# The last query block's maximum subtracted by GpSimd instead of ScalarE, GpSimd's other work spread over the heads

### What does this kernel compute?

```python
h = _layernorm(x, axis=-1) * (1 + ca) + sa
qkv = h @ Wqkv + bqkv                                  # 16 heads of 8 channels
att = jnp.einsum('bhqd,bhkd->bhqk', q, k) * scale + bias      # bias: causal, one per head
att = jax.nn.softmax(att, axis=-1)
y = jnp.einsum('bhqk,bhkd->bhqd', att, v)
x = x + ga * (y @ Wproj + bproj)
h = _layernorm(x, axis=-1) * (1 + cb) + sb
x = x + gb * ffn(h)
```

### Which lines change?

The shift moves from ScalarE to GpSimd, as a tensor_scalar with the maximum subtracted, so that VectorE's negation of the maximum (L967) goes away; it waits for the bias instruction of block 3 alone. GpSimd's order within a batch, before two powers, a division, eight splitting steps and a division in one row, each held only by its inputs, is now laid between the shifts: a division behind the shift of head 3, a power behind that of head 4, two splitting steps behind each of the shifts 9 to 12, a power behind the splitting steps of h = 10, a division behind the shift of head 13. The semaphore `pool_waits_passed` is only counted up.

```diff
--- before.py
+++ after.py
@@ -123,7 +123,6 @@
         biased = sb("biased", [P, 2, CAUSAL])
         rowmax = sb("rowmax", [P, 2, NQ], bf16)
         last_max = sb("last_max", [P, 2, 1])
-        neg_max = sb("neg_max", [P, 2, 1])
 
 
         vaug = sb("vaug", [P, NQ, H, W])
@@ -305,7 +304,6 @@
         feat_ready = [[sem(f"{m}_feat_ready{s}") for m in "qk"] for s in range(2)]
         scores_ready = sem("scores_ready")
         scores_free = sem("scores_free")
-        max_ready = sem("max_ready")
         shifted = sem("shifted")
         turned_ready = sem("turned_ready")
         turned_free = sem("turned_free")
@@ -317,6 +315,7 @@
         misc_ready = sem("misc_ready")
         misc_used = sem("misc_used")
         waits_passed = sem("waits_passed")
+        pool_waits_passed = sem("pool_waits_passed")
         prep_step = sem("prep_step")
         norm_step = sem("norm_step")
         silu_col_made = sem("silu_col_made")
@@ -620,6 +619,14 @@
                 pool.wait_ge(newton_step, n0 + 2)
                 pool.tensor_tensor(yT[:, pair, :], yT[:, pair, :], den[:, :], ALU.mult).then_inc(y_divided, 1)
 
+            def shift(b, h):
+
+                u, s = b * 16 + h, h % 2
+                pool.wait_ge(scores_free, u * 3 + 4)
+                pool.sem_inc(pool_waits_passed)
+                last = biased[:, s, OFF[NQ - 1]:CAUSAL]
+                pool.tensor_scalar(last, last, last_max[:, s, :], None, ALU.subtract).then_inc(shifted, 1)
+
             def power(b, var, out, ready, done):
                 pool.wait_ge(ready, b + 1)
                 pool.tensor_tensor(out[:, :], var[:, :], neg_half[:, :], ALU.pow).then_inc(done, 1)
@@ -641,17 +648,25 @@
             def batch(b, post, prep):
 
                 job = {j: first_job(b) + n for n, j in enumerate(jobs(post, prep))}
-                if prep:
-                    power(b + 1, var_eps, rstd, var_ready, rstd_ready)
-                if post:
-                    divide(b - 1, 1)
-                for n in range(8):
-                    if n == 2 and post:
+                for h in range(H):
+                    if h < H - 1:
+                        shift(b, h + 1)
+                    elif prep:
+                        shift(b + 1, 0)
+                    if h == 2 and post:
+                        divide(b - 1, 1)
+                    if h == 3 and prep:
+                        power(b + 1, var_eps, rstd, var_ready, rstd_ready)
+                    if h in (8, 9, 10, 11) and prep:
+                        n = 2 * (h - 8)
+                        for m in (n, n + 1):
+                            split_step(b + 1, job["q" if m < 4 else "k"] - m // 4, m)
+                    if h == 10 and post:
                         power(b - 1, var_eps2, rstd2, var2_ready, rstd2_ready)
-                    if prep:
-                        split_step(b + 1, job["q" if n < 4 else "k"] - n // 4, n)
-                divide(b, 0)
-
+                    if h == 12:
+                        divide(b, 0)
+
+            shift(0, 0)
             batch(0, False, True)
             pool.dma_start(sorted_d.rearrange("(t p) c -> p t c", p=P),
                            empty_row[:, :].unsqueeze(1).to_broadcast([P, SORTED, ROW])).then_inc(rows_zeroed, 16)
@@ -703,13 +718,6 @@
                     c0, n = (h % 8) * CAUSAL + 4 * P * k, BANK_COLS[k]
                     act.activation(probs[:, c0:c0 + n], turned_bank[k][:, 0:n], ACT.Exp).then_inc(turned_free, 1)
 
-            def shift(b, h):
-
-                u, s = b * 16 + h, h % 2
-                act.wait_ge(max_ready, u + 1)
-                last = biased[:, s, OFF[NQ - 1]:CAUSAL]
-                act.activation(last, last, ACT.Identity, bias=neg_max[:, s, :]).then_inc(shifted, 1)
-
             def y_copy(b, pair):
                 act.wait_ge(av_done, b * 4 + 2 * pair + 2 + 2)
                 act.activation(yT[:, pair, :], y_bank[:, :], ACT.Copy).then_inc(y_copied, 1)
@@ -754,10 +762,6 @@
                 job = {j: first_job(b) + n for n, j in enumerate(jobs(post, prep))}
                 for h in range(H):
                     exps(b, h)
-                    if h < H - 1:
-                        shift(b, h + 1)
-                    elif prep:
-                        shift(b + 1, 0)
                     if h == 0 and post:
                         y_copy(b - 1, 1)
                     if h == 8:
@@ -810,7 +814,6 @@
                 if j in (3, 4):
                     take_qk(j - 3, j - 2)
             act.wait_ge(hidden_used, 4 * STAGES)
-            shift(0, 0)
             batch(0, False, True)
             with act.Fori(1, B - 1) as b:
                 batch(b, True, True)
@@ -962,10 +965,6 @@
                         accum_out=rowmax[:, s, i:i + 1] if i < NQ - 1 else last_max[:, s, :])
                     if i != 1:
                         last.then_inc(scores_free, 1)
-                    if i == 2:
-                        dve.wait_ge(scores_free, u * 3 + 4)
-                        V.tensor_scalar(neg_max[:, s, :], last_max[:, s, :], -1.0, None, ALU.mult)\
-                         .then_inc(max_ready, 1)
 
             def make_silu_col(b):
                 V.tensor_copy(silu_col[:, :], siluT[:, ds(b, 1)].to_broadcast([P, P])).then_inc(silu_col_made, 1)
```

### What did one profiled run look like?

One profiled execution on the slowest core, in us unless ns is written; L12 is line 12 of the kernel. 1 busy time (PEld: TensorE's weight loads), 2 busy tenths in 40 slices (PEclk: granted clock), 3 DMA queues, 4 the chain that ended last, 5 costly groups with the idle time before them and its releaser, 6 DMA issues.

```text
span 853.8 us, 17883 instructions
## 1 busy us (share of the span) xinstructions
PE 677.7 (79%) x5275; PEld 427.6 (50%) x5276; DVE 517.4 (61%) x1970; ACT 433.0 (51%) x860; POOL 277.3 (32%) x326
## 2 busy tenths in 40 slices
PE   2846306996989989989989989989884799799980
PEld 0312104664665655655666666656553466455550
DVE  5655205554776777678667767756835597344445
ACT  5855004674666665766756746756631144233330
POOL 4223100252242242422512512512200067255553
PEclk9987656998999999999999999989965899899995
DMA  2899981046111011111110110111044276122216
GB/s 49 101 112 112 108 90 35 29 106 125 33 38 55 31 43 49 37 43 43 41 63 22 41 58 22 41 49 46 25 123 135 75 224 170 46 61 62 61 32 197
DMA packets 74418, 60.48 MB, mean 71 GB/s; under 512 B 13160, under 2 KB 66538, under 8 KB 74381
## 3 DMA queue, kind: packets, MB, share of 16 engines
q1 hardware_dynamic: 71036, 52.63, 29.2%
q0 software_dynamic: 3344, 7.39, 3.4%
HBM read 23.25 MB, written 14.72 MB: 44 GB/s over the span
## 4 chain that ended last, share of the span: by engine, by line
PE 48%; DVE 15%; DMA 13%; issue 10%; POOL 5%; ACT 5%; SPq 2%; DVEq 0%; ACTq 0%; POOLq 0%
PE turned_bank L1325 14%; DMA bias<-later 8%; PE score_bank L1309 7%; PE turned_bank L1498 6%; PE y_bank L1341 5%; POOL sorted_rows L673 4%; PE turned_bank L1328 4%; DVE later L921 3%; DMA bias<-biased 2%; DVE biased L959 2%; PE misc L1360 2%; PE misc L1290 2%; ACT probs L704 2%; SPq L417 2%; DVE later L1023 1%
## 5 line engine op out<-in xcount | busy, mean ns | idle before, releaser
L959 DVE CUSTOM_DVE_ANT_0 biased<-score_bank,bias 128x512 f32<-128x512 f32 (+3 forms) x512 | 227.7, 485 | 122.8 <-PE score_bank L1309 97.4
L704 ACT ACTIVATE probs<-turned_bank 128x512 f32<-128x512 f32 (+1 forms) x384 | 182.5, 524 | 112.7 <-PE turned_bank L1325 112.7
L1325 PE MATMUL turned_bank<-ident,biased 128*128 128x128 f32 x1280 | 234.1, 295 | 4.9 <-ACT biased L711 4.9
L1325 PEld LDWEIGHTS turned_bank<-ident,biased 128*128 128x128 f32 x1280 | 164.4, 148 | 43.6 <-issue 20.1
L1328 PE MATMUL turned_bank<-neg_ident,rowmax 128*128 128x128 bf16 x768 | 157.2, 227 | 0.0
L1309 PE MATMUL score_bank<-kf,qf 48*128 48x512 bf16 (+3 forms) x512 | 100.4, 309 | 63.3 <-DVE last_max L959 30.7
L711 ACT ACTIVATE biased<-biased,neg_max 128x512 f32<-128x512 f32 x128 | 92.5, 723 | 70.7 <-DVE neg_max L967 70.7
L1309 PEld LDWEIGHTS score_bank<-kf,qf 48*128 48x128 bf16 x512 | 38.9, 96 | 138.3 <-issue 45.2
L1498 PE MATMUL turned_bank<-bias 128*128 (+1 forms) x160 | 89.1, 639 | 9.9 <-issue 5.9
L625 POOL TENSOR_TENSOR rstd<-var_eps,neg_half 128x4 f32<-128x4 f32 x16 | 16.3, 1020 | 232.2 <-DVE var_eps L916 232.2
L1328 PEld LDWEIGHTS turned_bank<-neg_ident,rowmax 128*128 128x128 bf16 x768 | 87.8, 114 | 0.0
(11 more groups left out here) (191 smaller groups left out, 977.2 us busy)
## 6 DMA issues: line engine op xcount, KB each, us to landing
bias<-biased SPq DMA_DIRECT2D x11, 640.0 KB, 15.4
qf<-parts SPq DMA_DIRECT2D x192, 32.0 KB
kf<-parts SPq DMA_DIRECT2D x192, 32.0 KB
bias<-_L_ffn_gate_up_proj_dram SPq DMA_DIRECT2D x16, 256.0 KB
bias<-later SPq DMA_DIRECT2D x5, 640.0 KB, 15.7
sorted_rows<-empty_row POOLq DMA_DIRECT2D x1, 3096.0 KB, 22.6
bias<-sorted_rows SPq DMA_DIRECT2D x48, 64.5 KB
xt<-in_L_attn_x_dram SPq DMA_DIRECT2D x8, 256.0 KB, 3.0
```

The source lines that it names most:

```text
L704: act.activation(probs[:, c0:c0 + n], turned_bank[k][:, 0:n], ACT.Exp).then_inc(turned_free, 1)
L959: last = V.tensor_tensor_reduce(out=biased[:, s, OFF[i]:OFF[i] + n], in0=score_bank[k][:, c0:c0 + n], in1=bias_v[:, h, OFF[i]:OFF[i] + n], ...
L1325: last = mm(dst, biased[:, s, OFF[i] + j * P:OFF[i] + j * P + P], ident[:, :], is_transpose=True, start=True, stop=(i == NQ - 1))
```

### How long did it take before?

| | us |
|---|---|
| median of 3 runs | 853.61 (851.87 to 859.27) |
| profiled execution, its own time | 855.59 |
| its span | 853.8 |
| PE busy | 677.7 (79%) |
| VectorE busy | 517.4 (61%) |
| ScalarE busy | 433.0 (51%), of it the shift (L711) 92.5: 128 of 0.72 |
| GpSimd busy | 277.3 (32%) |
| splitting steps on GpSimd (L608), one input broadcast / two full inputs | 1.05 / 1.16 each |
| second layer norm on VectorE, us each: L921 128x128, L1023 and L1025 128x512 | 0.83, 1.33, 1.40 |
| first layer norm L921 128x128; residual L1005 128x512, us each | 0.34, 0.69 |

### What was predicted before the run?

PE was taken to bound most of a batch, VectorE and ScalarE heads 2 to 5 and 12. Sum: 853.6 - 9 (relief) - 9 (normalization) + 19 (stall at head 14) = 854.6, less 1 to 3 for heads 2 and 3: 853 us, range 837 to 869.

### Did it help?

Slower: a run takes 5.0% more time than it did.

The changed kernel takes 896.23 us (893.2 to 901.56), the kernel before beside it 856.44: ratio 1.0495, interval 1.0421 to 1.057. It is 5% slower, outside the predicted range.

The account below looks back on a forecast made before the run.

Parts of the forecast that it names:

- PE bounds the loop: Loop over heads: PE holds most of a batch, about 3 us a head; VectorE and ScalarE around heads 2 to 5 and 12.
- the stall at head 14: PE's turn of head 14: shift 14, queued behind the division, comes late; about 2.4 us a batch, 19 us in eight.
- The length of a shift: GpSimd: a shift taken at 1.04 us, like the subtraction with one broadcast input.
- the way to slower: GpSimd: tensor_scalar about 1.6 us, splits of heads 8 to 11 delay shifts, 1 to 2 us a batch; slower 0.30.
- VectorE's gates and normalization would hide most of the delay at head 4: Head 4: the division at head 2 delays shift 4 like shift 14, but VectorE's work hides most of it.
- a gain of 1.3 us a batch: VectorE's second normalization, no longer beside GpSimd's division: 1.3 us a batch, about 9 us in seven.
- the relief: ScalarE's shift (0.72 us a head) and VectorE's negation (about 0.07 us delay) removed: 7 to 10 us in the whole run.

### Why was the prediction wrong?

The forecast was 853 us, no change, from 837 to 869; measured were 896 us. The main cause is the queue on GpSimd. The shift of the next head (the subtraction of the maximum), which PE waits for in the middle of each turn, stands in program order behind whole divisions of 5 us and behind splitting steps, and PE stood idle 53.4 us for it. With nothing changed but each division cut into four instructions between four shifts, the kernel took 833.7 us instead of 896.2. The idle time costs a second time: PE's granted clock drops to 0.50 behind most of these waits, so that 32 values matmuls take 4.05 to 4.4 us instead of 2.36. Of the 38.6 us by which the profiled span grew, 18.0 are PE's busy time, for the same matmuls, and 20.6 its idle time.

- That PE bounds the loop was right. So was the place of the trouble in part: the stall at head 14 behind the second division was forecast at 2.4 us a batch, and that step of PE grew by 1.8 us in four of six batches (by 3.8 and 4.7 us in the two others).
- The length of a shift was the term that was mis-sized. The forecast took 1.04 us, from a subtraction with one broadcast input; the tensor_scalar with the maximum as a column takes 1.58 us. Written as a tensor_tensor with the maximum broadcast it does take 1.04 us, and the kernel then took 875.9 us: about 20 of the 40 us are this half microsecond, because it is paid several times in a row in a queue. But with the very length that was forecast the kernel was still 23 us above 853 and outside the range, so this term is not the whole error: head 4, head 12 and the clock, below, are the rest. The forecast had named a shift of 1.6 us as the way to slower and priced it at 867 us, which was 29 us short.
- The Trainium skill, GPSIMD Engine Reference, section 4.1 Engine selection, says that one-input elementwise operations run roughly at line rate there and two-input ones about twice as slow as on VectorE. For the first the measurement differs and decides: the tensor_scalar, with one tensor input and the maximum as a column, took 1.58 us for 512 columns, more than the two-input multiplications of the division with 1.28 us. The second agrees: a two-input instruction of that shape took 0.69 us on VectorE.
- That VectorE's gates and normalization would hide most of the delay at head 4 failed. PE was idle there for 2.81 us, the power behind the division came late and held VectorE's first normalization for 1.77 us of the same time, and the step from the scores of head 5 to those of head 6 grew from 5.95 to 9.50 us.
- Head 12 was forecast as a gain of 1.3 us a batch, by freeing the second normalization from the division. Its first four instructions did fall from 3.03 to 1.67 us. But with shifts of 1.58 us between two splitting steps each, the power came 2.00 us late and the shift of head 12 later still: PE idle for 2.26 us, the step of 7.05 us grown to 9.98. With the shift of 1.04 us the wait was 0.55 us and the step 6.57, a gain of 0.5 us a batch instead of 1.3.
- The clock was missing from the sum altogether. With PE's waits at heads 4 and 12 filled by transposes that nobody uses (and the one at head 14 in part), and the shifts no earlier, the clock in the loop went from 0.90 to 0.97, the values groups behind heads 4 and 12 were back at 2.36 us, and the kernel took 879.3 us: 15 us of the loss by the ratios, 17 by the medians, were the clock. With the shorter shift as well, and the wait of head 14 filled to its end, it took 866.1 us, inside the range that had been forecast without a clock; filled by a quarter, leaving 1.85 us idle, it gained nothing, 882.3 us.
- What the relief gave is not settled: the steps of a batch that have no new wait take 43.0 us instead of 45.2, but 1.4 of these 2.2 us lie right behind a long wait of PE, in which VectorE gets ahead, and no run separates them. But GpSimd's new order by itself, with the shift still on ScalarE, gave 844.2 us, 1.5% faster: the division at the top of a batch now runs ahead of the power, and is over when VectorE makes the gates, whose two long instructions take 0.41 and 0.32 us instead of 1.26 and 1.25. The forecast had no term for this. With the shifts between, the gates ran beside the division again (1.48 and 0.67 us).

What stays open: when an idle wait of PE brings the clock down and when it doesn't. Waits for the late shift are not alone in it. In the kernel before, PE waits 1.3 to 1.9 us for VectorE's maximum, behind the gates or behind the second normalization, and behind six of these waits between 240 and 620 us the clock falls, behind others not. A stretch behind the first of the six:

```profile
243.00:251.00 8.00, 5.77 (x50) 3.51 (x43) 6.25 (x20) 1.74 (x4) 2.25 (x2) 0.79 0.14 45
```

With the shift of 1.04 us the clock fell in four batches behind such a wait of 1.2 us, ahead of head 14's wait for the shift. So how much of a difference between two kernels the late shift's own clock loss makes is known only for the filled waits. The splitting steps were never spread further with the shift of 1.58 us, so what head 12's wait costs by itself was not measured.

### What carries over to other kernels?

An engine that idles two thirds of the time is no free place for a link that another engine waits for in every iteration: what counts is the longest uninterrupted run of its other work in front of that link, against the slack of the link, and not its busy share. If such a link moves there, cut the other work into pieces shorter than the slack and put one behind each link; here that turned 5% slower into 2% faster. Price an instruction on GpSimd by its own form, and price each idle wait of PE of 1 to 3 us with what the clock may take behind it.

### What did the runs show of the hardware?

- The same in-place subtraction of one value per partition from 128x512 f32 took 1.58 us on GpSimd as tensor_scalar with a column operand, and 1.04 us as tensor_tensor with that column broadcast along the row; 0.72 us on ScalarE.
- Behind idle waits of PE of 1.2 to 3.1 us the granted clock was at 0.50 in many batches, and stayed there for 3.5 to 17.5 us of nearly uninterrupted matmuls; with the waits of 2.8 and 2.3 us at heads 4 and 12 filled by small transposes it stayed at 1.00. It was not so every time: in the kernel with divisions in pieces, waits of 2.25 us at head 12 were followed by a values group of 2.36 us in some batches and of 4.06 us in others.
- VectorE's work on SBUF alone slows down beside GpSimd's elementwise work: 128x256 f32 in 1.26 us instead of 0.41, four 128x128 in 3.03 instead of 1.11. Its bias and maximum instruction, which reads one operand from PSUM, did not slow down: 0.42 us at 256 columns beside the division and 0.41 without. The Trainium skill, GPSIMD Engine Reference, section 1 Specifications, says that GpSimd shares its SBUF interfaces with VectorE and contends with instructions of two SBUF inputs or in a two-port mode. The row of 1.26 us, of an instruction with two inputs, agrees; in which mode the one-input instructions ran, no row here shows.
